# Order of the first loads and key transposes in a two-layer attention kernel

**Profiler page.** One profiled execution on the slowest core, in us unless ns is written; L12 is line 12 of the kernel. 1 busy time (PEld: TensorE's weight loads), 2 busy tenths in 40 slices (PEclk: granted clock), 3 DMA queues, 4 the chain that ended last, 5 costly groups with the idle time before them and its releaser, 6 DMA issues.

```text
span 221.5 us, 6113 instructions
## 1 busy us (share of the span) xinstructions
PE 195.2 (88%) x2114; PEld 160.9 (73%) x2114; DVE 162.5 (73%) x605; ACT 134.7 (61%) x377; POOL 88.2 (40%) x200
## 2 busy tenths in 40 slices
PE   2450787899999999999999999999999999999992
PEld 0230465566777766777789977978798999999992
DVE  1460598997999999999999999675746356564215
ACT  3320065678657978569787576985685565566440
POOL 9594036343432537254413583430106025523541
PEclk9999999999999999999999999999999999999999
DMA  5999532735342090516750000550000000000000
GB/s 168 357 355 242 115 60 41 131 63 93 70 85 43 3 176 16 98 35 62 99 98 0 1 15 4 95 98 0 3 0 6 12 3 13 3 12 12 15 0 24
DMA packets 39587, 15.09 MB, mean 68 GB/s; under 512 B 34179, under 2 KB 38659, under 8 KB 39302
## 3 DMA queue, kind: packets, MB, share of 16 engines
q1 hardware_dynamic: 38982, 14.00, 30.1%
q10 hardware_dynamic: 576, 0.72, 0.9%
HBM read 5.80 MB, written 0.52 MB: 29 GB/s over the span
## 4 chain that ended last, share of the span: by engine, by line
PE 69%; DVE 14%; issue 9%; DMA 3%; POOL 2%; ACT 1%; SPq 0%; DVEq 0%; ACTq 0%
PE ps_A L818 13%; PE ps_B L805 12%; PE ps_O L735 6%; PE ps_Q L689 5%; PE ps_A L656 5%; PE ps_A L658 5%; PE ps_B L673 4%; PE ps_B L671 4%; DMA x_sb<-in_x 3%; DVE mx L1034 3%; PE ps_O L743 2%; PE ps_X L705 2%; PE ps_A L814 2%; PE ps_P L717 1%; PE ps_O L753 1%
## 5 line engine op out<-in xcount | busy, mean ns | idle before, releaser
L1034 DVE TENSOR_REDUCE mx<-ps_A 128x4 f32<-128x512 f32 x64 | 42.7, 681 | 11.2 <-PE ps_A L658 11.1
L932 ACT ACTIVATE hid<-ps_B,b_sb 128x128 f32<-128x128 f32 x128 | 35.8, 379 | 20.0 <-PE ps_B L805 19.8
L883 ACT ACTIVATE probs<-ps_B 128x512 f32<-128x512 f32 x64 | 36.9, 605 | 9.3 <-PE ps_B L673 9.2
L656 PE MATMUL ps_A<-m_b,id_b 128*128 128x512 bf16 x64 | 25.3, 395 | 10.0 <-issue 9.6
L805 PE MATMUL ps_B<-mxT,w_sb 128*128 128x128 f32 x256 | 33.1, 278 | 0.0
L635 POOL TENSOR_TENSOR yc<-yc 128x512 f32<-128x512 f32 (+2 forms) x21 | 17.3, 823 | 36.4 <-DVE yc L1199 35.2
L818 PEld LDWEIGHTS ps_A<-w_sb,hid 128*128 128x128 f32 x256 | 31.1, 192 | 0.6
L818 PE MATMUL ps_A<-w_sb,hid 128*128 128x128 f32 x256 | 31.2, 275 | 0.0
L805 PEld LDWEIGHTS ps_B<-mxT,w_sb 128*128 128x128 f32 x256 | 30.4, 192 | 0.4 <-issue 0.4
L673 PEld LDWEIGHTS ps_B<-qmT,kblk 118*128 118x128 bf16 x256 | 19.8, 97 | 8.2
L658 PE MATMUL ps_A<-kblk,qT 112*128 112x256 bf16 x128 | 25.5, 281 | 0.0
(11 more groups left out here) (133 smaller groups left out, 399.0 us busy)
## 6 DMA issues: line engine op xcount, KB each, us to landing
w_sb<-in_m1T SPq DMA_DIRECT2D x1, 1024.0 KB, 6.7
w_sb<-in_m2T SPq DMA_DIRECT2D x1, 1024.0 KB, 7.8
m_i<-in_mask SPq DMA_DIRECT2D x1, 512.0 KB, 8.8
m0T_i<-in_mask0T SPq DMA_DIRECT2D x1, 512.0 KB, 9.5
out_y<-out_sb SPq DMA_DIRECT2D x8, 64.0 KB, 1.5
x_sb<-in_x SPq DMA_DIRECT2D x1, 448.0 KB, 7.5
ctx_sb<-in_ctxT ACTq DMA_DIRECT2D x1, 448.0 KB, 6.4
wf_sb<-in_wg SPq DMA_DIRECT2D x1, 256.0 KB, 8.4
```

The source lines that it names most:

```text
L656: pe.matmul(o[:, :].rearrange("p (h k) -> p h k", h=4), id_b[:, :], m, start=True, stop=False)
L883: ends(act.activation(probs[:, n % 2, 4 * i:4 * i + 4, :], psum("exp", n, i)[:, :].rearrange("p (h k) -> p h k", h=4), ACT.Exp, scale=ATTN ...
L932: ins = act.activation(hid[:, b % 2, 4 * i + c, :], psum("z", b, i)[:, c * P:(c + 1) * P], ACT.Relu, bias=b1_sb[:, 4 * i + c:4 * i + c + 1])
L1034: ends(dve.tensor_reduce(mx[:, n % 2, 4 * i:4 * i + 4], psum("max", n, i)[:, :].rearrange("p (h k) -> p h k", h=4), AX.X, ALU.max), "dve.max")
```

**Timings so far.**

- time, median of 3 runs: 222.78 us (222.42 to 223.64)
- the profiled execution: 223.34 us, span 221.5 us
- PE busy (TensorE matmul): 195.2 us, 88% of the span
- DVE busy (VectorE): 162.5 us, 73%
- ACT busy (ScalarE): 134.7 us, 61%
- POOL busy (GpSimd): 88.2 us, 40%
- chain of waits: PE 69%, DVE 14%, issue 9%, DMA 3%

**Computes.**

```python
x = x + L0_xattn(layernorm(x), ctx, ctx, mask0, Wq, Wk, Wv, Wo)       # mask0: one per batch
x = x + L0_ffn(layernorm(x), w_gate, w_up, w_down)                    # ternary weights, 8-bit activations, silu(gate) * up
x = x + L1_xattn(layernorm(x), ctx, ctx, mask1, Wq, Wk, Wv, Wo, bo)   # one mask for all batches
x = x + L1_ffn(layernorm(x), W1, b1, W2, b2, Wg, bg)                  # 8 experts, weighted by a top-2 softmax gate
```

**Change tried.** SyncE issues five loads (x, constants, and the masks of batches 0 and 1) and then starts on its steps; the other loads are issued in four portions, each behind one of the first four key transposes. `AFTER_KEYS` tells the scheduler so, and the masks from batch 2 on have semaphores of their own. VectorE writes the zeros of `kst` and of the first `qst` buffer, GpSimd the other constants, a few of them later. The bfloat16 identity is made after the first statistics, TensorE waits for the constants only where it first uses them, and ScalarE runs an exponential on one column ahead of its first step. The unit order (two units of layer 1 earlier) and the scheduler's tables are replaced.

```diff
-UNIT_ORDER = ((0, 0), (0, 1), (0, 2), (0, 3), (0, 4), (0, 5), (0, 6), (1, 0), (0, 7), (1, 1), (1, 2),
+UNIT_ORDER = ((0, 0), (0, 1), (0, 2), (0, 3), (0, 4), (0, 5), (1, 0), (1, 1), (0, 6), (0, 7), (1, 2),
               (1, 3), (1, 4), (1, 5), (1, 6), (1, 7))
...
+AFTER_KEYS = {"dve.mk": (2, 1), "dve.ws": (0, 1), "pool.m1": (0, 2), "dve.bp": (0, 2)}
...
+        if name in AFTER_KEYS and b >= AFTER_KEYS[name][0]:
+            needs.append(("sp.ks", AFTER_KEYS[name][1], 0))
...
             sp.dma_start(x_sb[:, 0, :], x[0]).then_inc(s_x0, 16)
             sp.dma_start(cst_sb[:, :], cst).then_inc(s_cst, 16)
             sp.dma_start(x_sb[:, 1:NB, :], x[1:NB].rearrange("b t d -> t b d")).then_inc(s_x, 16)
-            sp.dma_start(m0_i[:, :, :], mask0.rearrange("b q k -> q b k")).then_inc(s_mask[0], 16)
-            sp.dma_start(m0T_i[:, :, :], mask0T).then_inc(s_mask[1], 16)
-            sp.dma_start(wo_sb[0][:, :], w0o).then_inc(s_wo, 16)
...
+            def masks(part, first, last):
+                sp.dma_start(m0_i[:, first:last, :], mask0[first:last].rearrange("b q k -> q b k")
+                             ).then_inc(s_mask[2 * part], 16)
+                sp.dma_start(m0T_i[:, first:last, :], mask0T[:, first:last, :]).then_inc(s_mask[2 * part + 1], 16)
+
+            def later_loads(n):
+
+                if n == 0:
+                    sp.dma_start(wo_sb[0][:, :], w0o).then_inc(s_wo, 16)
+                if n == 1:
+                    masks(1, 2, NB)
+                    for k, src in enumerate((wg, wu, wd)):
+                        sp.dma_start(wf_sb[:, k, :], src).then_inc(s_wf[k], 16)
+                if n == 2:
+                    sp.dma_start(m1_i[:, :], mask1).then_inc(s_mask1[0], 16)
+                    sp.dma_start(m1T_i[:, :], mask1T).then_inc(s_mask1[1], 16)
+                    for dst, src in ((wq_sb[1], w1q), (wkv_sb[1], w1kv), (wo_sb[1], w1o),
+                                     (bo_sb, bo.partition_broadcast(P))):
+                        sp.dma_start(dst[:, :], src).then_inc(s_w1, 16)
+                    sp.dma_start(b2_sb[0:3, :], mb2.partition_broadcast(3)).then_inc(s_b2, 16)
+                if n == 3:
+                    sp.dma_start(w1_sb[:, :, :], m1T).then_inc(s_moe, 16)
+                    sp.dma_start(w2_sb[:, :, :], m2T).then_inc(s_moe, 16)
...
+            masks(0, 0, 2)
...
                                            ).then_inc(ks_landed[n % 2], 16)
+                    later_loads(n)
...
-            for i in range(2):
-                zeros(kst[:, i, :, :, :]).then_inc(small_ready, 1)
-            zeros(qst[:, 0, :, :])
-            pool.wait_ge(small_ready, 3)
-            for i in range(2):
+            pool.memset(v_sb[:, :, :, DH:DH + 1], 1.0).then_inc(zeros_ready, 1)
...
+            for i in range(2):
+                pool.wait_ge(kst_zero, i + 1)
...
-            pe.wait_ge(s_cst, 16)
-            pe.wait_ge(id_ready, 1)
...
+            act.wait_ge(half_ready, 1)
+            act.activation(warm[:, :], half[:, :], ACT.Exp)
...
-            dve.wait_ge(s_cst, 16)
-            dve.tensor_copy(id_b[:, :], ident).then_inc(id_ready, 1)
+            zeros = lambda ap: dve.memset(ap.bitcast(F32), 0.0)
+            zeros(kst[:, 0, :, :, :]).then_inc(kst_zero, 1)
+            zeros(qst[:, 0, :, :]).then_inc(qst_zero, 1)
+            zeros(kst[:, 1, :, :, :]).then_inc(kst_zero, 1)
```

More of the change, by code:

```diff
@@ L226 @@
 )
-ARRIVES = {"dve.st": (4.2, 7.2), "pe.kv": (5.0, 7.2), "dve.mk": (10.5, 10.5), "dve.ws": (12.0, 12.5, 13.0),
-           "pool.m1": (13.5,), "pool.xb": (15.0,), "dve.bp": (16.0,), "pe.logit": (21.0,), "pe.xT": (5.0,)}
+ARRIVES = {"dve.st": (3.3, 7.2), "pe.kv": (3.7, 7.2), "dve.mk": (7.0, 7.0, 15.0), "dve.ws": (17.0, 17.5, 18.0),
+           "pool.m1": (21.0,), "pool.xb": (24.0,), "dve.bp": (24.0,), "pe.logit": (34.0,), "pe.xT": (3.5,)}
+AFTER_KEYS = {"dve.mk": (2, 1), "dve.ws": (0, 1), "pool.m1": (0, 2), "dve.bp": (0, 2)}
 AFTER_LAYER0 = ("dve.st", "pool.xb")
@@ L233 @@
 PATIENCE = 0.01
-START = (-36, -22, 2, -46, 42, 62, 14, 36, 63, 53, 102, 61, 36, 4, 44, -80)
+START = (-52, -44, 20, 12, 22, 133, 38, 67, 117, 100, 152, 77, 98, 83, 149, 113)
 BIAS = (
[L236 to L257, removed]
@@ new lines @@
+    {"dve.ws": 9, "pe.wm": -7, "dve.wm": -40, "dve.wa": -199, "dve.wb": -120, "dve.wc": -59,
+     "pool.m1": -65, "dve.bp": 82, "dve.mk": 22, "dve.st": 60, "dve.ag": -240, "pool.pw": -64,
+     "dve.nm": -149, "pe.kv": 108, "act.kh": -35, "act.v": -157, "dve.rk": 63, "pool.km": -161,
+     "pool.kl": -24, "sp.ks": -63, "pe.xT": 71, "act.xT": -122, "pe.q": -112, "act.qh": -58, "dve.rq": 74,
+     "pool.qm": -255, "pool.ql": -151, "pe.qs": -15, "act.qs": -258, "pe.max": -46, "dve.max": 25,
+     "dve.m1": -90, "dve.mr": -87, "dve.m2": -51, "dve.m3": -77, "pe.qb": -2, "act.qb": -32, "pe.exp": -13,
+     "act.exp": 103, "pe.pv": -94, "act.pv": -151, "pe.oT": 22, "dve.rd": -35, "pe.aT": -138, "act.aT": 32,
+     "pe.wo": 26, "dve.wo": -60, "dve.fs": 110, "pool.fp": 132, "dve.fn": -70, "dve.q0": -151,
+     "dve.qa": 28, "dve.qi": -195, "dve.qc": 13, "dve.xr": -63, "dve.xq": -257, "pe.fxT": -131,
+     "act.fxT": 130, "pe.gate": -146, "act.th": -71, "dve.z1": -20, "pe.up": -88, "dve.up": 56,
+     "dve.h0": -195, "dve.h1": 162, "dve.h2": 246, "dve.h3": 71, "dve.hr": 4, "dve.hq": -206,
+     "pe.hT": -131, "act.hT": 14, "pe.down": 26, "dve.dn": 20},
@@ new lines @@
+    {"pool.xb": 134, "dve.st": 60, "dve.ag": -27, "pool.pw": 150, "dve.nm": -12, "pe.kv": 197,
+     "act.kh": -149, "act.v": -32, "dve.rk": -152, "pool.km": -56, "pool.kl": 200, "sp.ks": -9,
+     "pe.xT": -179, "act.xT": -225, "pe.q": -24, "act.qh": 29, "dve.rq": -20, "pool.qm": 89, "pool.ql": 49,
+     "pe.qs": -15, "act.qs": 220, "pe.max": -172, "dve.max": -43, "dve.m1": 95, "dve.mr": -52,
+     "dve.m2": -69, "dve.m3": 84, "pe.qb": 73, "act.qb": -31, "pe.exp": 4, "act.exp": -67, "pe.pv": 51,
+     "act.pv": 49, "pe.oT": -169, "dve.rd": 89, "dve.at": 154, "pe.aT": -103, "act.aT": 108, "pe.wo": -76,
+     "dve.wo": 75, "dve.fs": -9, "dve.fa": 309, "pool.fp": -42, "dve.fn": -34, "pe.mxT": 82, "act.mxT": 21,
+     "pe.logit": 16, "dve.lg": -156, "dve.t8": -101, "dve.td": 25, "dve.ti": -29, "dve.tc": 4, "act.e": 27,
+     "dve.c1": 67, "dve.c2": -234, "dve.c3": -100, "dve.c4": 5, "dve.c5": 163, "pe.z": 119, "act.z": -81,
+     "pe.y": 185, "dve.y": 53, "pool.sum": 102, "sp.out": -144},
@@ L428, in build @@
         half = sb("half", [P, 1])
+        warm = sb("warm", [P, 1])
         xh = sb("xh", [P, 2, P])
@@ L474, in build @@
             "cst", "x0", "x", "ctx0", "ctx", "w0q", "w0kv", "w1", "w0o", "b2", "moe")]
-        s_mask, s_mask1 = [sem("mask0_in"), sem("mask0T_in")], [sem("mask1_in"), sem("mask1T_in")]
+        s_mask, s_mask1 = [sem(f"mask0{k}_in{i}") for i in range(2) for k in ("", "T")], [sem("mask1_in"), sem("mask1T_in")]
         s_wf = [sem(f"wf_in{k}") for k in range(3)]
@@ L480, in build @@
         s_out = [sem("out_stored0"), sem("out_stored1")]
-        var_ready, small_ready = sem("var_ready"), sem("small_ready")
+        var_ready, small_ready, half_ready = sem("var_ready"), sem("small_ready"), sem("half_ready")
+        kst_zero, qst_zero, b2_zero = sem("kst_zero"), sem("qst_zero"), sem("b2_zero")
         sum_ready = sem("sum_ready")
@@ L524, in _ @@
             sp.dma_start(x_sb[:, 1:NB, :], x[1:NB].rearrange("b t d -> t b d")).then_inc(s_x, 16)
-            sp.dma_start(m0_i[:, :, :], mask0.rearrange("b q k -> q b k")).then_inc(s_mask[0], 16)
-            sp.dma_start(m0T_i[:, :, :], mask0T).then_inc(s_mask[1], 16)
-            sp.dma_start(wo_sb[0][:, :], w0o).then_inc(s_wo, 16)
-            for k, src in enumerate((wg, wu, wd)):
-                sp.dma_start(wf_sb[:, k, :], src).then_inc(s_wf[k], 16)
-            sp.dma_start(m1_i[:, :], mask1).then_inc(s_mask1[0], 16)
@@ L531, in _ @@
[L531 to L537, removed]
@@ L538, in _ @@
-            sp.dma_start(b1_sb[:, :], mb1).then_inc(s_moe, 16)
-            sp.dma_start(gT_sb[:, :], gT).then_inc(s_moe, 16)
-            sp.dma_start(gb_sb[:, :], gb.partition_broadcast(P)).then_inc(s_moe, 16)
+            def masks(part, first, last):
+                sp.dma_start(m0_i[:, first:last, :], mask0[first:last].rearrange("b q k -> q b k")
+                             ).then_inc(s_mask[2 * part], 16)
+                sp.dma_start(m0T_i[:, first:last, :], mask0T[:, first:last, :]).then_inc(s_mask[2 * part + 1], 16)
@@ new lines, in later_loads @@
+            def later_loads(n):
[15 more added lines that the diff above has]
+                    sp.dma_start(w2_sb[:, :, :], m2T).then_inc(s_moe, 16)
+                    sp.dma_start(b1_sb[:, :], mb1).then_inc(s_moe, 16)
+                    sp.dma_start(gT_sb[:, :], gT).then_inc(s_moe, 16)
+                    sp.dma_start(gb_sb[:, :], gb.partition_broadcast(P)).then_inc(s_moe, 16)
@@ L577, in sum_part @@
                 pool.wait_ge(sum_ready, sums[0])
```

(42 more changed lines are left out.)

**Forecast.** The prediction took the start as bound by SyncE's load queue, not by an engine: 222.8 - 11.7 (earlier scores) + 3.5 (given back) = 214.6 us. It predicted 214.5 us, between 210.5 and 218.5; faster 0.93.

**Outcome.** The edit saved 3.1% of the run time.

The kernel after takes 215.43 us (median of 4 runs, 214.87 to 216.64) against 222.6 us before: a ratio of 0.9689, 95% interval 0.9646 to 0.9731, or 7.2 us less. The forecast was 214.5 us, between 210.5 and 218.5. The execution whose profile follows took 216.64 us, the longest of the four, with a mean granted clock of 0.987; the other three took 214.87 to 215.87 us at 0.998 to 1.0.

A forecast was written before the change was run, and what follows sets the result against it.

The forecast's parts named there:

- The start: First score matmul, at 23.43 us before: keys sent at about 7.2 us, transpose landing 4.3 us later, scores some 11.7 us earlier.
- What is given back: Work that filled the old wait now stands among the scores: 2 us of TensorE and 1.5 us of VectorE time returned.
- The later loads: Masks from batch 2 on, weights and 2 MB of experts queue between later transposes, with time to spare; no cost given.
- The constants: Shared memsets and an early table load let the first keys go at about 7.2 us.
- The strongest way to the other side: Third transpose behind 1.5 MB, fifth behind 2 MB; both engines starve twice for about 6 us; 224 us; slower 0.04.
- Unit order and tables: The new unit order and ranks, taken as neutral: no term in the sum.

**Why the prediction was right.**

The prediction said that the first scores wait for the key transposes, which SyncE issues only behind all 21 loads, and that issuing them earlier moves the start forward nearly one for one. It gave 214.5 us (210.5 to 218.5); 215.43 us was measured.

**The main cause is the place of the first key transposes in SyncE's order of issue.** With all loads put back in front of them, and everything else of the change kept, the first score went back from 14.3 to 22.6 us and the time to 223.78 us, against 222.53 us for the kernel before in the same series. With only the first two transposes moved ahead in the kernel before, behind eleven loads, the time was 216.77 us against 222.24 us: 5.5 of the change's 7.2 us. The place counts twice. In the kernel after the first transpose is sent 6.75 us earlier (7.36 against 14.11 us), and it lands 3.8 us later instead of 9.2 us, with fewer loads ahead of it. The prediction counted 4.3 us, the median of all 16 transposes of the kernel before, where the first one took 9.2; it gave no reason why the first should land so soon, but it did.

**The start, forecast to come 11.7 us earlier, came 9.1 us earlier.** The prediction took the landing of the transposed keys as the last thing that the first score waits for: 7.2 us for the keys plus 4.3 us for a transpose (11.5 us, which it rounds up to 11.7). The keys did as forecast: sent at 7.36 us, landed at about 11.2 us. What ends last now is the queries of the same unit, ready at 14.25 us. The trace of the kernel before had the sign of it: there they were ready at 13.95 us, so that earlier keys alone could not bring the first score, at 23.43 us, forward by more than 9.5 us. The sum left this second input out. In the kernel after VectorE converts two masks ahead of the query residue, and stood 2.93 us for a mask load that landed at 9.1 us; then GpSimd puts work of unit 1 between the two query steps. With the conversions moved behind the residue the first score came at 13.65 us, so this wait holds 0.66 us; that GpSimd's order holds the next part was not tested. The step that was mis-sized is the gain at the start: 9.1 us (23.4 less 14.3) in place of 11.7.

**What is given back, forecast at 3.5 us, was 2.4 us, and its split was wrong.** The prediction said that work which filled the old wait would now stand among the scores, and returned 2 us of TensorE's time and 1.5 us of VectorE's. For TensorE this did not come about: its busy time ahead of the first score is 6.44 us after and 6.33 us before, with 20 matmul instructions in each. For VectorE it did: ahead of the first score it is busy 7.10 against 7.14 us, but 2.30 us of the new figure are memsets of zeros (0.91 + 0.48 + 0.91) that GpSimd wrote before, so some 2.3 us of its other work now stand behind the first score. What TensorE lost is idle time right behind the first score, 3.09 us instead of 0.65, in short waits: 1.2 us for VectorE's maxima, 1.4 us for ScalarE's copies of the queries and 0.5 us for VectorE's step on the keys. The longest, 0.94 us at 23.9 us, comes behind mask conversions and sums of the feed-forward weights on VectorE, which is the kind of work that the prediction named.

The two errors of the sum point opposite ways and partly cancel: -11.7 + 3.5 = -8.2 forecast, -9.1 + 2.4 = -6.7 between the profiled spans, where 1.4 us more busy time and 1.3 us less idle time later nearly cancel too. That the time came within 1 us of the forecast is in part luck.

**The later loads were forecast to have time to spare; the masks of batches 2 to 7 had none.** Issued behind the second transpose, they landed at 20.0 us, and VectorE, which had their conversion ahead of the maxima of the second unit, stood 1.07 us for them. The chain of waits runs through this load (5.04 us) and not through the first score. What the wait costs in time no run shows.

**The constants, which the prediction credited with sending the keys at 7.2 us, bring nothing that can be measured.** They do send them 1 us earlier (7.36 against 8.32 us). But with the constants of before the kernel takes 214.59 us (ratio 0.9652, interval 0.9630 to 0.9674), no more than the kernel after, because the keys no longer end last: sent at 8.32 us they land at about 12.1 us, and the queries are ready at 13.67 us. The early exponential moves the load of ScalarE's table from 3.51 to 2.74 us; that load, 1.28 us long, was over before ScalarE's first copy in either kernel (4.8 us against 5.1 before, 4.0 against 5.2 after). The Trainium skill, "ScalarE: Activation LUTs", section "What ACT_TABLE_LOAD costs", gives about 1283 ns for a table load, and this trace agrees (1.28 us).

**The strongest way to the other side did not come about.** It had the third transpose wait behind 1.5 MB of loads and the fifth behind 2 MB, and the engines starve twice for about 6 us. The third went at 19.00 us, at once after GpSimd had finished its keys (18.54 + 0.43 us), and none of the 16 took longer than 5.8 us to land.

**Unit order and tables.** They were taken as neutral. With late keys they are at best that: the kernel with all loads first has them and takes 223.78 us. How the 1.7 us between the change (7.2 us) and the two moved transposes (5.5 us) divide among the unit order, the tables and the portions of the loads stays open: no run separated them. The first score of the change comes 2.6 us before that of the two moved transposes (14.3 against 16.9 us), whose keys, behind eleven loads, took 7.4 us to land.

**What to carry to other kernels.**

Here the loads in front of the first key transpose were part of its latency, by the time of their issue and by a later landing (9.2 us behind 21 loads, 3.8 us behind five). Look at what the last-ending wait at the start stands behind, and move that transfer, with its own inputs, ahead of what is wanted later. Then look in the same trace for when the next input is ready, since that bounds the gain: here the queries, ready at 13.95 us in the kernel before, allowed 9.5 us at most where 11.7 us were forecast. And a transfer that waits for compute delays what its queue issues behind it: with two mask loads behind the first two transposes the time was 219.06 us, with them in front 216.77 us.

**What the runs showed of the hardware.**

A transpose that is sent behind loads still in flight landed late, and its issue held SyncE longer. The first transpose was sent at the same time in two kernels: in the kernel after with the constants of before, behind five loads (first two lines), and in the kernel before with two transposes moved ahead, behind nine (last two lines; issue in ns, start in us):

```profile
L566 SPq DMA_TRANSPOSE kblk<-kst x1: 1667/1667/1667, 8.3 to 8.3; - x1
DMA to landing us min/median/max: 3.8/3.8/3.8
```

```profile
L536 SPq DMA_TRANSPOSE kblk<-kst x1: 5155/5155/5155, 8.3 to 8.3; - x1
DMA to landing us min/median/max: 7.1/7.1/7.1
```

With all loads first it took 8.9 us to land and its issue 6.77 us.

SyncE's wait for keys holds back the loads behind it: in the kernel after SyncE issues nothing between 3.4 us and 7.36 us, when the first keys are ready, and the loads that stand behind follow from 9.09 us on. The Trainium skill, "DMA: Bandwidth & Descriptors", section "Anatomy of one DMA — SWDGE (gpsimd) path", says that DMA engines do not wait on semaphores and that the wait happens on the issuing sequencer before dispatch; the traces here agree.

The granted clock fell to the lower of its two levels, 1.2 GHz, in the profiled execution of the kernel after, 10 us after the first score. Stretches of 2 us:

```profile
22.00:24.00 2.00, 0.68 (x6) 0.40 (x7) 2.00 (x5) 1.31 (x3) 0.00 (x0) 1.00 1.00 235
24.00:26.00 2.00, 2.00 (x14) 1.21 (x15) 1.97 (x10) 0.00 (x0) 1.18 (x4) 0.78 0.61 155
26.00:28.00 2.00, 2.00 (x16) 1.51 (x14) 2.00 (x7) 1.31 (x3) 1.86 (x4) 0.50 0.11 35
```

Just before, TensorE was busy for 0.68 of 2 us, and for 6.61 of the 9.70 us from the first score on. While the clock reads 0.50 the mask matmuls take 0.63 us, against 0.38 us at 29 us. In the runs with the constants of before and with the first mask conversions moved later on VectorE the clock reads 1.00 in the same stretch, 24 to 32 us. The reading does not tell all: in the kernel before the first four mask matmuls, after 9.57 us without work, take 0.58 to 0.63 us while it reads 1.00.
